# Scaling a recommender branch's turned blocks in place of scaling and turning its rows

**Profiler page.** One profiled execution on the slowest core, in us unless ns is written; L12 is line 12 of the kernel. 1 busy time (PEld: TensorE's weight loads), 2 busy tenths in 40 slices (PEclk: granted clock), 3 DMA queues, 4 the chain that ended last, 5 costly groups with the idle time before them and its releaser, 6 DMA issues.

```text
span 486.1 us, 6620 instructions
## 1 busy us (share of the span) xinstructions
PE 478.7 (98%) x2610; PEld 454.2 (93%) x2612; DVE 351.2 (72%) x357; ACT 215.4 (44%) x207; POOL 116.0 (24%) x102
## 2 busy tenths in 40 slices
PE   8999999999999999999999999999999999999997
PEld 5899999999999989999899999999999999999873
DVE  6788887758778865964858867768778785672665
ACT  5874544334444434344535335254434424341564
POOL 6777888778810000000000000000000000000230
PEclk9999999999999999999999999999999999999999
DMA  8367878446684571429789886423954552310000
GB/s 207 90 199 243 292 207 291 112 140 197 196 220 158 179 235 53 157 76 310 233 290 342 213 234 192 146 80 137 271 185 165 179 171 89 115 65 1 1 1 0
DMA packets 35690, 81.07 MB, mean 167 GB/s; under 512 B 6050, under 2 KB 9644, under 8 KB 35565
## 3 DMA queue, kind: packets, MB, share of 16 engines
q1 hardware_dynamic: 29361, 73.28, 48.1%
q10 hardware_dynamic: 3616, 6.75, 3.9%
q0 software_dynamic: 2688, 0.69, 1.3%
HBM read 70.41 MB, written 6.62 MB: 158 GB/s over the span
## 4 chain that ended last, share of the span: by engine, by line
PE 83%; DVE 8%; ACT 3%; DMA 2%; issue 1%; SPq 1%; ACTq 0%; DVEq 0%
PE looked L1131 12%; PE looked L1132 12%; PE looked L1133 12%; PE distance L1133 12%; PE distance L1131 12%; PE distance L1132 12%; PE looked L1099 2%; PE looked L1224 2%; DMA opB<-blocks 2%; DVE feat_lo L971 1%; PE distance L1224 1%; DVE feat L893 1%; PE tail L1105 1%; DVE feat L851 1%; DVE halves L812 1%
## 5 line engine op out<-in xcount | busy, mean ns | idle before, releaser
L701 ACT ACTIVATE w_hi<-w_raw 128x1600 fp32r<-128x1600 f32 (+2 forms) x48 | 67.0, 1395 | 161.1 <-PE distance L1133 149.7
L966 DVE TENSOR_TENSOR w_lo<-w_raw,w_hi 128x1600 fp32r<-128x1600 f32 (+4 forms) x61 | 79.7, 1325 | 79.5 <-ACT w_hi L701 79.5
L1131 PE MATMUL looked<-w_hi,feat_hi 128*128 128x400 f32 (+1 forms) x364 | 127.4, 350 | 1.8 <-DVE feat_lo L971 1.5
L1132 PE MATMUL looked<-w_lo,feat_hi 128*128 128x400 f32 (+1 forms) x364 | 125.5, 345 | 0.0
L1133 PE MATMUL looked<-w_hi,feat_lo 128*128 128x400 f32 (+1 forms) x364 | 125.3, 344 | 0.0
L1133 PE MATMUL distance<-w_hi,feat_lo 128*128 128x400 f32 (+1 forms) x364 | 125.2, 344 | 0.0
L1131 PE MATMUL distance<-w_hi,feat_hi 128*128 128x400 f32 (+1 forms) x364 | 125.1, 344 | 0.0
L1132 PE MATMUL distance<-w_lo,feat_hi 128*128 128x400 f32 (+1 forms) x364 | 124.6, 342 | 0.0
L550 POOL DMA_INDIRECT rows_b<-in_emb,table_row x84 | 106.2, 1265 | 25.6 <-issue 25.3
L971 DVE TENSOR_TENSOR feat_lo<-feat,feat_hi 128x2048 fp32r<-128x2048 f32 (+4 forms) x61 | 99.8, 1653 | 1.4 <-ACT feat_hi L703 1.4
L558 POOL TENSOR_TENSOR feat_lo<-feat,feat_hi 100x512 fp32r<-100x512 f32 x6 | 7.8, 1293 | 329.3 <-ACT feat L733 329.3
(11 more groups left out here) (150 smaller groups left out, 297.3 us busy)
## 6 DMA issues: line engine op xcount, KB each, us to landing
w_raw<-in_w SPq DMA_DIRECT2D x30, 800.0 KB, 4.9
w_raw<-in_w SPq DMA_DIRECT2D x20, 600.0 KB, 3.9
opB<-blocks SPq DMA_DIRECT2D x29, 256.0 KB, 4.5
opC<-blocks SPq DMA_DIRECT2D x7, 768.0 KB, 5.9
opB<-blocks SPq DMA_DIRECT2D x7, 512.0 KB, 7.2
blocks<-emb_t ACTq DMA_DIRECT2D x6, 512.0 KB, 3.8
opB<-blocks SPq DMA_DIRECT2D x2, 1024.0 KB, 9.0
blocks<-proj_t ACTq DMA_DIRECT2D x7, 256.0 KB, 5.3
```

Of the source, the lines that this page charges most:

```text
L701: act.activation(w_hi[0:R, s, 0:T, :], w_raw[0:R, s, 0:T, :], ACT.Copy).then_inc(w_hi_ready, 1)
L966: last = dve.tensor_tensor(w_lo[0:R, s, a:b, :], w_raw[0:R, s, a:b, :], w_hi[0:R, s, a:b, :].bitcast(fp32), ALU.subtract)
L1131: pe.matmul(out, hi, w_hi[0:R, s, q, :], start=start, stop=False)
L1132: pe.matmul(out, hi, w_lo[0:R, s, q, :], start=False, stop=False)
```

**Old kernel.**

| what | value |
|---|---|
| time, median of 3 runs | 487.52 us (487.13 to 488.54) |
| the profiled execution: its time, its span | 487.93 us, 486.1 us |
| TensorE matmul busy | 478.7 us, 98% |
| VectorE busy | 351.2 us, 72% |
| ScalarE busy | 215.4 us, 44% |
| DMA, mean over the span | 167 GB/s |
| fetch of one operand tile, 256 KB (`opB<-blocks`), issue to landing | 4.5 us, median of 29 |
| fetch of four tiles' weights, 800 KB, issue to landing | 4.9 us, median of 30 |

**Task.**

```python
xe = emb[x + OFFSETS[None, :]]                     # 512 x 39 x 16
z = jnp.max(xe, axis=2)
a = relu(relu(z @ sen_w1.T + sen_b1) @ sen_w2.T + sen_b2)
x_sen = a[:, :, None] * xe                         # the rows of branch 1
# bilinear: proj = v @ W.T ; p = proj[:, I_IDX] * v[:, J_IDX]
x_con = concatenate([bilinear(xe, Wb1), bilinear(x_sen, Wb2)], axis=1)
h = x_con
for w, b, g, be in ...:                            # three layers of 400
    h = relu(bn(h @ w.T + b, g, be))
return h @ mw3.T + mb3
```

**Patch.** Branch 1 no longer touches the sample-major rows. SyncE fetches each block that branch 0 stored back from the scratch tensor into spare room on the chip, and beside it the gate's rows for that block, each repeated over 16 partitions by the DMA; VectorE multiplies the two, and the result is stored and projected. The gate's fourth stage, its turn back to samples on TensorE, and branch 1's transposes and their copies on ScalarE are gone. Block 0 of branch 0, which was not stored for itself, now is. The gate starts one step earlier, and the blocks' work stands at other steps of the plan.

```diff
-GATE_AFTER = 16
+GATE_AFTER = 15
 place_block(0, 3, 7)
 place_block(0, 4, 15)
-beside(BESIDE_DVE, GATE_AFTER - 1, "gate", 0)
-for stage in range(4):
+beside(BESIDE_DVE, GATE_AFTER, "peak")
+for stage in range(3):
     beside(BESIDE_PE, GATE_AFTER + stage, "gate", stage)
-    if stage < 3:
-        beside(BESIDE_ACT, GATE_AFTER + stage + 1, "gate", stage)
+    beside(BESIDE_ACT, GATE_AFTER + stage + 1, "gate", stage)
 for J in range(BLOCKS):
-    beside(BESIDE_DVE, GATE_AFTER + 4 + J, "gate", 3, J)
-    place_block(1, J, GATE_AFTER + 5 + J)
+    beside(BESIDE_SP, GATE_AFTER + 4 + J, "fetch", J)
+    beside(BESIDE_DVE, GATE_AFTER + 5 + J, "scale", J)
+    beside(BESIDE_PE, GATE_AFTER + 6 + J, "project", 1, J)
+    beside(BESIDE_ACT, GATE_AFTER + 6 + J, "store", J)
+    beside(BESIDE_ACT, GATE_AFTER + 7 + J, "project", 1, J)
...
+        spare = [flat(rows_b), halves.rearrange("p x f e -> p (x f e)"), flat(rows_b),
+                 halves.rearrange("p x f e -> p (x f e)"), flat(gate_all)]
+        fetched_rows = [spare[J][:, 0:BATCH] for J in range(BLOCKS)]
+        fetched_gate = [spare[J][:, BATCH:2 * BATCH] for J in range(BLOCKS)]
+        scaled_rows = [emb_t[:, 1, :], emb_t[:, 0, :]] + fetched_rows[2:]
...
             weights(2, 2, 0, 0)
+            sp.dma_start(scratch[0, 0, 0:P, :], emb_t[:, 0, :]).then_inc(v_stored[0], 16)
             sp.wait_ge(embt_ready, 2)
...
+            def fetch(J):
+                R, w = ROWS[J], WIDTH[J]
+                if J == 0:
+                    sp.wait_ge(z_ready, 2)
+                    sp.wait_ge(embt_ps_ready, BLOCKS)
+                    sp.wait_ge(gate_ready, 3)
+                if J in (2, 3):
+                    sp.wait_ge(embt_ready, BLOCKS + J - 1)
+                sp.wait_ge(v_stored[J], rows_stored(0, J))
+                first = P if J == 1 else 0
+                sp.dma_start(fetched_rows[J][0:R, :], scratch[0, J, first:first + R, :]).then_inc(fetched[J], 16)
+                sp.dma_start(fetched_gate[J][0:R, :], gate_t[SLOTS * J:SLOTS * J + w, 2, :].unsqueeze(1).to_broadcast(
+                    [w, CHANNELS, BATCH])).then_inc(fetched[J], 16)
...
+            def store_scaled(J):
+                act.wait_ge(embt_ready, BLOCKS + J + 1)
+                store(1, J, scaled_rows[J][0:ROWS[J], :].unsqueeze(1))
...
-                if stage == 3:
-                    dve.wait_ge(gate_ps_ready, 4)
-                    dve.wait_ge(embt_ps_ready, BLOCKS)
-                    w = WIDTH[j]
-                    rows = block_rows(j)
-                    a = gate_ps1[:, 0:BT * FIELDS].rearrange("p (t f) -> p t f", t=BT)
-                    a = a[:, :, SLOTS * j:SLOTS * j + w].unsqueeze(3).to_broadcast([P, BT, w, CHANNELS])
-                    dve.tensor_tensor(rows, rows, a, ALU.mult).then_inc(gated, 1)
+            def scale(J):
+                R = ROWS[J]
+                dve.wait_ge(fetched[J], 32)
+                dve.wait_ge(embt_ready, BLOCKS + J)
+                if J < 2:
+                    o = BLOCKS - 2 + J
+                    dve.wait_ge(v_stored[o], 16)
+                    dve.wait_ge(proj_ps_ready, o + 1)
+                dve.tensor_tensor(scaled_rows[J][0:R, :], fetched_rows[J][0:R, :], fetched_gate[J][0:R, :],
+                                  ALU.mult).then_inc(embt_ready, 1)
...
-                else:
-                    pe.wait_ge(gate_ready, 3)
-                    for t in range(BT):
-                        last = pe.transpose(gate_ps1[:, t * FIELDS:(t + 1) * FIELDS],
-                                            gate_t[:, 2, t * P:(t + 1) * P], ident[0:FIELDS, 0:FIELDS])
```

More of the change, by code:

```diff
@@ L171, in diag_dmas, with rows_stored @@
     return 7 + (4 if STEPS[n % NSTEP][1] in (1, 3) else 0) - (2 if n < NSTEP and STEPS[n][1] == 1 else 0)
+def rows_stored(br, J):
+    return 16 * (br + 1) + (16 if J == 0 else 0)
 def diag_count(n):
@@ L280, in build @@
         side_of = [(looked[0], looked[1])[g % 2] for g in range(len(GROUPS) - 1)] + [tail]
-        emb_ps, gate_ps0, gate_ps1 = [bank[6], bank[4]], bank[6], bank[7]
+        emb_ps, gate_ps0, gate_ps1 = [bank[6], bank[4]], bank[4], bank[7]
         proj_ps = lambda m: bank[7] if m == 0 else bank[5]
@@ L339, in build @@
         gate_ready = sem("gate_ready")
-        gated = sem("gated")
+        fetched = [sem(f"fetched{j}") for j in range(BLOCKS)]
         h0_copied = sem("h0_copied")
@@ L436, in diag @@
                     sp.wait_ge(feat_ready, last_diag(n) + 1)
-                    sp.wait_ge(v_stored[J], 16 * (br + 1))
+                    sp.wait_ge(v_stored[J], rows_stored(br, J))
                     sp.wait_ge(p_stored[J], 16 * (br + 1))
@@ L444, in diag @@
                 else:
-                    sp.wait_ge(v_stored[J - 1], 16 * (br + 1))
+                    sp.wait_ge(v_stored[J - 1], rows_stored(br, J - 1))
                     sp.wait_ge(p_stored[J - 1], 16 * (br + 1))
@@ L502, in mlp @@
                 sp.dma_start(mlp_raw[0:CH, :, :, :].rearrange("p l k o -> p (l k) o"), w12_in).then_inc(mlp_in, 16)
-            beside_steps = {"diag": diag, "mlp": mlp}
+            def fetch(J):
[11 more added lines that the diff above has]
+                    [w, CHANNELS, BATCH])).then_inc(fetched[J], 16)
+            beside_steps = {"diag": diag, "mlp": mlp, "fetch": fetch}
             for what, *args in walk(BESIDE_SP):
@@ L564, in turn, with store @@
             def turn(br, J):
[L565 to L571, removed]
-                    act.wait_ge(proj_ps_ready, o + 1)
[L573 to L578, removed]
+                R = ROWS[J]
+                act.wait_ge(embt_ps_ready, J + 1)
+                if J >= 2:
+                    o = J - 2
+                    act.wait_ge(feat_ready, (1, 3, 4)[o])
+                    act.wait_ge(v_stored[o], rows_stored(0, o))
+                    act.wait_ge(proj_ps_ready, o + 1)
+                act.activation(emb_t[0:R, J % 2, :], emb_ps[J % 2][0:R, :], ACT.Copy).then_inc(embt_ready, 1)
+                if J >= 2:
+                    act.wait_ge(embt_ready, J + 1)
+                    store(0, J, emb_t[0:R, J % 2:J % 2 + 1, :])
+            def store(br, J, rows):
+                R = ROWS[J]
                 act.dma_start(scratch[br, J, 0:2 * R, :].rearrange("(u r) b -> r u b", u=2),
-                              emb_t[0:R, m % 2:m % 2 + 1, :].to_broadcast([R, 2, BATCH])).then_inc(v_stored[J], 16)
+                              rows.to_broadcast([R, 2, BATCH])).then_inc(v_stored[J], 16)
+            def store_scaled(J):
+                act.wait_ge(embt_ready, BLOCKS + J + 1)
+                store(1, J, scaled_rows[J][0:ROWS[J], :].unsqueeze(1))
             def project(br, J):
@@ L687, in mlp @@
                 act.activation(mlp_hi[0:CH, layer, :, :], mlp_raw[0:CH, layer, :, :], ACT.Copy).then_inc(mlp_hi_ready, 1)
-            beside_steps = {"turn": turn, "project": project, "gate": gate, "mlp": mlp}
+            beside_steps = {"turn": turn, "project": project, "gate": gate, "mlp": mlp, "store": store_scaled}
             for what, *args in walk(BESIDE_ACT):
@@ new lines, in peak @@
+            def peak():
+                dve.wait_ge(packed, 1)
+                for j in range(2, BLOCKS):
+                    dve.wait_ge(gathered[j], 16 * BT * GATHERED[j])
+                most = zmax[:, :].rearrange("p (t f) -> p t f", t=BT)
+                dve.tensor_reduce(most[:, :, 0:BLOCK_PICKED], halves[:, 0:BT, 0:BLOCK_PICKED, :],
+                                  AX.X, ALU.max).then_inc(z_ready, 1)
+                dve.tensor_reduce(most[:, :, BLOCK_PICKED:FIELDS], rows_b[:, :, :].rearrange("p t (f e) -> p t f e", e=CHANNELS),
+                                  AX.X, ALU.max).then_inc(z_ready, 1)
@@ L942, in _ @@
                 if what != "run":
-                    (gate if what == "gate" else mlp)(*args)
+                    {"peak": peak, "scale": scale, "mlp": mlp}[what](*args)
                     continue
@@ L948, in _ @@
                 T, R = TILES[m0], STEP_ROWS[m0]
-                parts = [(0, 2), (2, T)] if br == 0 and n0 <= GATE_AFTER else [(0, T)]
+                parts = [(0, 2), (2, T)] if br == 0 and n0 <= GATE_AFTER + 1 else [(0, T)]
                 if kind == "rot":
@@ L960, in body @@
                         if (br, J) == (0, 1):
-                            dve.wait_ge(v_stored[0], 16)
+                            dve.wait_ge(v_stored[0], rows_stored(0, 0))
                             dve.wait_ge(p_stored[0], 16)
@@ L1038, in turn @@
                 m, R = br * BLOCKS + J, ROWS[J]
-                if br == 0 and SLOTS * J < PICKED:
+                if SLOTS * J < PICKED:
                     if SLOTS * J < BLOCK_PICKED:
@@ L1043, in turn @@
                         pe.wait_ge(packed, 1)
-                if br == 0 and GATHERED[J]:
+                if GATHERED[J]:
                     pe.wait_ge(gathered[J], 16 * BT * GATHERED[J])
-                if br == 1:
-                    pe.wait_ge(gated, J + 1)
                 if m >= 2:
```

(5 more changed lines are left out.)

**Predicted.** The prediction took TensorE to bound the kernel where the change acts, and summed 487.5 - 2.6 - 0.6 + 0.2 = 484.5 us, range 483.0 to 487.0, with chances 0.74 faster, 0.15 within 0.3%, 0.11 slower.

**Effect.** Change in run time: +0.33%.

| | before | after |
|---|---|---|
| median of seven runs each | 487.57 us (487.13 to 488.54) | 489.54 us (488.21 to 490.75) |
| the profiled execution: its time, its span | 487.93 us, 486.1 us | 488.42 us, 486.6 us |
| TensorE matmul busy | 478.7 us | 476.3 us |
| ScalarE busy | 215.4 us | 212.7 us |

The ratio is 1.0033, with a 95% interval of 1.0020 to 1.0045: slower by 2.0 us in the median, where 484.5 us had been forecast. The profiled execution is one of the quicker ones, so the trace shows the kind of loss, and less than the median's amount of it.

The account below looks back on a forecast made before the run.

Parts of the forecast that it names:

- 2.6 us of transposes: On TensorE: four transposes for each of branch 1's five blocks and four of the gate go, saving 2.6 us.
- 0.6 us of idle time: TensorE's 0.84 us idle after 234 us mostly goes, as SyncE's wait for branch 1's projected block shrinks: about 0.6 us.
- 0.2 us for the crowding by ten fetches: Ten added fetches of 256 KB fall where DMA engines are 31% to 49% busy: nothing certain, 0.2 us charged.
- The strongest way to the other side: SyncE's in-order queue waits for the gate, loads slip, TensorE runs dry 4 to 5 us: about 489 us; slower 0.11.

**Why the prediction was wrong.**

**The main cause.** The gate's fetch reads seven or eight partitions 16 times each, and that transfer is slow. It stands in SyncE's queue in front of weights and operands, so TensorE starves behind it. With the same 256 KB a block read from 128 partitions instead, and order, wait and bytes as in the changed kernel, the time was 485.0 us (ratio to the kernel before 0.9931, 0.9907 to 0.9956), where the changed kernel took 489.5 us (1.0033, 1.0020 to 1.0045): by the ratios, a difference of about 1.0%, or 5 us.

**The gains were about right.** The forecast took 2.6 us of transposes and 0.6 us of idle time away, 3.2 us together. TensorE's busy time fell by 2.4 us. With the gate's fetch cut to 2 KB the kernel took 484.7 us, a ratio of 0.9929 (0.9905 to 0.9953), or 3.5 us less than before by the ratio, with an interval of 2.3 to 4.6 us. Its idle time from 165 to 262 us was 0.4 us in place of 0.84 us, so that of the 0.6 us about 0.4 us came.

**The step that failed: 0.2 us for the crowding by ten fetches.** That term of the sum measured about 5 us. It was worked out from the 4.5 us in which an operand fetch of 256 KB lands, and from DMA shares of 31% to 49%. That row is of a transfer from DRAM rows to 128 partitions, and the five fetches of stored blocks are like it: alone they cost nothing, 484.7 us (ratio 0.9929) with them whole and the gate's cut to 2 KB, and 484.7 us (0.9930) with all fetches cut. The other five are another kind of transfer, with the same size and the same number of rows written, but seven or eight partitions as their source. With only the gate's fetch whole, the DMA engines were 40% to 50% busy and moved 57 to 66 GB/s just after the first was issued, and the five landed 7.2 to 8.0 us after their issue, in place of the 4.5 us that the forecast took. Its packets were few and slow: eight were under way at a time, and one of 2 KB took 0.30 us, against 0.084 us in the median of SyncE's queue in the kernel before. In the changed kernel ScalarE waited 18.2 us for weights between 165 and 262 us, against 1.7 us before, and TensorE idled 3.5 us, against 0.84 us.

The Trainium skill has two rules that bear on this. The Trainium skill's "SBUF — State Buffer", section "Door 1: The DMA port swizzle", gives a transfer's rate by the memory ports that its partitions reach, 27.2 GB/s each; eight partitions in a row, from a multiple of eight, reach two ports by its formula, an estimated 54 GB/s by that page. The trace agrees with the rate: 57 and 66 GB/s, and eight packets of 2 KB in 0.30 us are an estimated 55 GB/s. The Trainium skill's "DMA: Bandwidth & Descriptors", section "Rules for kernel authors", says that an outermost dimension smaller than 16 confines a transfer to at most that many engines; the gate's fetch has eight or seven there. The trace agrees: shares of 40% and 50%, eight packets at a time, and eight or seven landing signals for such a fetch, where one from 128 partitions has 16. The narrowing to eight is not the whole of it: eight packets at a time of 0.084 us would move an estimated 195 GB/s, and the trace has 57 and 66. The longer packets are the larger part. That the ports lengthen them is not shown by a run of its own, since reading 128 partitions changed both.

**The strongest way to the other side: the right time for the wrong reason.** The forecast named SyncE's first fetch waiting for the gate, which would hold up the loads behind it by half a step and let TensorE run dry for 4 to 5 us, at 489 us. That the measured 489.5 us lies beside this is luck. The wait was there, 13.7 us, and the loads right behind the first fetch, the weights of step 20, went out 8.5 us later. But it costs nothing measurable alone: with a hold of 7.3 us at that place and no fetches the kernel before took 488.0 us, a ratio of 1.0003 (0.9990 to 1.0015). And with the whole wait of 13.7 us and all fetches cut it took 484.7 us. In the trace of before, step 20's weights were issued at 166.99 us and ScalarE split them at 182.71 us, 15.7 us later; they landed in 4.5 us, which leaves an estimated 11.2 us of slack, and that swallows the delay of 8.5 us.

**The place matters together with the reads.** With all fetches whole, but one step later in the queue, so that step 20's loads go out at 167.5 us, the kernel took 485.8 us (0.9953, 0.9935 to 0.9972), and TensorE still idled 1.8 us. That fits slow reads that hurt most right in front of loads whose slack the wait has largely used, 8.5 of an estimated 11.2 us. But which of the two that run mended, the wait ahead of the loads or the reads ahead of them, it does not tell, since it moves both; no run drops the wait alone.

**What stays open.** The fetches of stored blocks are free when the gate's are fast, but with the gate's fetch whole and the blocks' cut the median was 487.3 us (486.2 to 490.8; ratio 0.9985, 0.9962 to 1.0009), below the changed kernel's. By the ratios the gate's fetches alone cost about 2.7 us, against 484.7 us with all fetches cut, and the other half of the 5 us came only with both whole. So the two do not simply add: beside slow transfers, ordinary ones cost something as well. The mean granted TensorE clock, as a share of full speed, has a part that is not explained either: the three slowest of the changed kernel's seven runs (489.8 to 490.8 us) had 0.997, and the two slowest of the ten with the gate's fetch alone whole (490.4 and 490.8 us) 0.996 and 0.993, where every other run whose clock is on record had 0.999 or 1.0. The traces are of other executions, at 1.0, so no trace shows where that clock fell. The spread from run to run tells less: it was 2.5 us in the changed kernel and 4.7 us with the gate's fetch alone whole, but the kernel before had 2.3 us too.

**What to carry to other kernels.**

A DMA is priced by its pattern and not by its bytes alone: repeating a few partitions' rows over many on the way (7.4 us to land here, in the median) is a different transfer from a plain copy of the same size (4.5 us in the page of before), and the nearest row of the profile has to be one with the same kind of source. A low mean DMA share does not make a transfer free, because what counts is what stands behind it in its queue at that moment; put fetches that wait or run slowly behind the loads that the next step needs. And where a new wait and new transfers arrive together, cut each alone before blaming the one that the trace shows longest: here the 13.7 us wait was harmless.

**What the runs showed of the hardware.**

Reading eight partitions repeatedly moved 57 to 66 GB/s at a DMA share of 0.4 to 0.5, with eight packets under way at a time, each of 2 KB taking 0.30 us where 0.084 us is the median of the kernel before. Over the 10 us in which the first two such fetches run, the changed kernel moved 188 GB/s at a DMA share of 0.74, and with the same bytes read from 128 partitions 237 GB/s at the same share. A busy DMA share thus tells little of the rate. The slow transfers also reached back into the issuing queue: an operand load behind them took 2.44 us to issue, against 0.38 us before, and the longest issue 3.59 us, where no single one took more than 1.9 us in the kernel before and 1.6 us with the reads from 128 partitions.
